# Softmax sums of an attention kernel: laid out by DMAs and divided once a sequence, in place of transposes and a division per group

**Trace summary.** How to read it: one execution, slowest core, us unless ns; L and a number is a source line. 1 busy time by engine, 2 the same in 40 slices (tenths; PEclk the granted TensorE clock), 3 DMA queues, 4 the chain that set the end, 5 groups by cost and what they waited for, 6 DMA issues and landing times.

```text
span 186.1 us, 2683 instructions; the slowest of 8 cores (182.8 to 186.1 us)
## 1 busy us (share of the span) xinstructions
PE 174.6 (94%) x872; PEld 109.1 (59%) x872; DVE 116.4 (63%) x244; ACT 102.0 (55%) x203; POOL 96.8 (52%) x105
## 2 busy tenths in 40 slices
PE   5896999998995999999999999999999999998993
PEld 2375888885861566656554464747474747463542
DVE  1588678799363344637652079888888886885112
ACT  3356755533550211335412087888787876979860
POOL 3249102200227999899999035858585854313000
PEclk9999999999997899999999999999999999999998
DMA  4899900183189778867782000000000001000001
GB/s 122 199 274 324 256 5 4 38 207 93 30 218 225 221 205 212 218 149 221 215 212 56 0 0 0 0 4 0 0 0 4 2 0 56 4 0 0 4 0 58
DMA packets 11798, 17.85 MB, mean 96 GB/s; under 512 B 1992, under 2 KB 5448, under 8 KB 11592
## 3 DMA queue, kind: packets, MB, share of 16 engines
q1 hardware_dynamic: 11688, 16.63, 33.7%
q0 software_dynamic: 96, 1.05, 2.7%
HBM read 13.87 MB, written 0.66 MB: 78 GB/s over the span
## 4 chain that ended last, share of the span: by engine, by line
PE 73%; DVE 6%; ACT 6%; POOL 5%; DMA 5%; issue 3%; SPq 1%; POOLq 0%; ACTq 0%; DVEq 0%
PE sums_ps L1018 16%; PE score_pair L1068 10%; PE quad L1047 10%; PE sums_ps L1095 9%; PE quad L949 4%; PE quad L951 4%; PE quad L950 4%; PE quad L1036 4%; DMA raw<-wt_rows 3%; PE score_pair L1140 3%; POOL passing L370 3%; PE misc_ps L945 2%; DVE hidden L745 2%; ACT hidden L557 2%; DMA wt_rows<-wt 1%
## 5 line engine op out<-in xcount | busy, mean ns | idle before, releaser
L557 ACT ACTIVATE hidden<-score_pair 128x512 f32<-128x512 f32 x76 | 42.7, 598 | 16.7 <-PE score_pair L1068 14.5
L380 POOL TENSOR_TENSOR hidden<-hidden,raw 128x512 f32<-128x512 f32 x32 | 40.4, 1306 | 4.1 <-DMA raw<-wt_rows 3.3
L462 ACT ACTIVATE hidden<-quad 128x512 f32<-128x512 f32 x34 | 20.3, 600 | 39.0 <-PE quad L951 39.0
L745 DVE TENSOR_TENSOR hidden<-quad,hidden 128x512 f32<-128x512 f32 x34 | 23.3, 689 | 26.5 <-PE quad L951 21.8
L1018 PE MATMUL sums_ps<-hidden,wd 128*128 128x512 f32 x68 | 33.6, 618 | 2.3 <-POOL hidden L380 2.3
L790 DVE TENSOR_REDUCE parts<-quad 128x4 f32<-128x1024 f32 x28 | 33.7, 1220 | 3.1 <-PE quad L1047 1.8
L424 POOL TENSOR_SCALAR_AFFINE_SELECT hidden<-hidden 128x512 f32<-128x512 f32 x28 | 17.8, 635 | 26.4 <-ACT hidden L557 26.2
L949 PE MATMUL quad<-xt_hi,gate_up 128*128 128x512 f32 x66 | 31.1, 472 | 0.2 <-DVE hidden L745 0.2
L1068 PE MATMUL score_pair<-gate_up,kq_rows 120*128 120x512 f32 (+1 forms) x76 | 30.3, 442 | 0.4 <-ACT gate_up L565 0.2
L407 POOL TENSOR_TENSOR gate_up<-kq_rows,const 128x512 fp32r<-128x512 f32 x24 | 24.4, 1040 | 6.4 <-PE quad L1036 6.4
L951 PE MATMUL quad<-xt_lo,gate_up 128*128 128x512 f32 x66 | 26.1, 395 | 0.0
(11 more groups left out here) (142 smaller groups left out, 197.9 us busy)
## 6 DMA issues: line engine op xcount, KB each, us to landing
raw<-wt_rows SPq DMA_DIRECT2D x32, 256.0 KB, 4.2
kq_rows<-kq_split SPq DMA_DIRECT2D x24, 128.0 KB, 2.6
wd<-in_wd SPq DMA_DIRECT2D x1, 1088.0 KB, 10.5
kq_rows<-in_fixed POOLq DMA_DIRECT2D x2, 512.0 KB, 6.1
raw<-in_wg SPq DMA_DIRECT2D x3, 256.0 KB, 6.7
raw<-in_wu SPq DMA_DIRECT2D x3, 256.0 KB, 8.5
x_rows<-in_x SPq DMA_DIRECT2D x2, 256.0 KB, 4.6
out<-result SPq DMA_DIRECT2D x1, 256.0 KB, 2.3
```

What stands on the lines that cost most here:

```text
L380: pool.tensor_tensor(slot, slot, spread[:, c % SPREAD_RING, r % CHUNK, :], ALU.mult).then_inc(weighted, 1)
L557: act.activation(weights[kb][:, :, qb * P:(qb + 1) * P], bank("score", n, p).rearrange("p (j q) -> p j q", j=PER), ACT.Exp).then_inc(score ...
L745: V.tensor_tensor(slot, up_ps[k % 2], slot, ALU.mult).then_inc(hidden_full, 1)
```

**Old kernel.**

| what | before |
| --- | --- |
| time, median of 3 (lowest to highest) | 187.5 us (186.95 to 187.58) |
| time of the profiled execution | 187.79 us |
| its span on the slowest core | 186.1 us (cores: 182.8 to 186.1) |
| TensorE busy | 174.6 us, 94% of the span |
| VectorE busy | 116.4 us, 63% |
| ScalarE busy | 102.0 us, 55% |
| GpSimd busy | 96.8 us, 52% |
| TensorE on the chain that ended last | 73% of the span |
| copy of turned heads, first sequence, on the chain | 0.60 us, from 152.26 us |
| DMA, issue to landing (median): a fill of `kq_rows` | 2.6 us |
| DMA, issue to landing (median): half of the result | 2.0 us |

**Task.**

```python
# B, S, D = 16, 512, 128; H, Dh = 16, 8
q, k, v = heads(xn @ Wq.T + bq), heads(xn @ Wk.T + bk), heads(xn @ Wv.T + bv)
scores = jnp.einsum('bhqd,bhkd->bhqk', q, k) / math.sqrt(Dh) + alibi
weights = softmax(where(causal, scores, -inf))
y = jnp.einsum('bhqk,bhkd->bhqd', weights, v)
attn = y.transpose(0, 2, 1, 3).reshape(B, S, D) @ Wo.T + bo
out = x + attn + ffn(xn)
```

**Change tried.** The ones beside the values now take 8 columns for each head, so that a head's 8 sums and 8 equal copies of its denominator come out on neighbouring partitions. `sums_t` has two buffers. After each group but the last, 4 DMAs copy the denominators to `divisor_t` and 4 copy the sums to `heads_t`, both laid out as the projection wants them, so that nothing is transposed. VectorE inverts a whole sequence's denominators at once (128 x 512) and multiplies once. For the first sequence this stands in groups 4 and 5 of 0 to 7, and the projection in group 6. For the second it covers 3 groups (96 partitions) behind the maxima of the last; half of the DMAs of group 6 are issued by GpSimd. The last group's denominators are spread over 32 partitions each by a matmul with a 0/1 matrix (`pick`), inverted in halves (128 x 256), and its projection adds onto that of the other three. Masks, `wo`, `wo_last` and `pick` are loaded at other places than before, and part of the fill of `values` stands later in GpSimd's program.

```diff
-        VALUES = TILES * HEADS * (DH + 1)
-        values = held("values", [P, B, VALUES + 32])
+        wv, bv = held("wv", [D, D]), held("bv", [P, D])
+
+        VALUES = TILES * HEADS * 2 * DH
+        values = held("values", [P, B, VALUES + BLOCK - 2 * DH])
...
+        sums_t, heads_t, divisor_t = [[hidden[:, 2 * w + n, :] for n in range(2)] for w in range(3)]
+        raw_masks = hidden[:, HIDDEN_RING - 1, 0:2 * P]
+        last_heads, last_divisor = hidden[:, 6, :], hidden[:, 7, :]
...
+        DIVIDE_AT, PROJECT_AT = (GROUPS, GROUPS + 1), GROUPS + 2
...
+        half_divisor_ps = [quad[:, 0, 0:HALF * P], misc_ps[:, 0:HALF * P]]
         half_project_ps = [quad[:, 2 + h, HALF * P:] for h in range(2)]
+
+        def place_divisors(engine, n, js, placed):
+
+            b, g = divmod(n, GROUPS)
+            for j in js:
+                to, at = g * BLOCK + j * DH, j * BLOCK + DH
+                engine.dma_start(divisor_t[b][to:to + DH, :], sums_t[n % 2][at:at + DH, :]).then_inc(placed, 16)
+
+        def place_heads(engine, n, js, placed):
+
+            b, g = divmod(n, GROUPS)
+            for j in js:
+                to, at = g * BLOCK + j * DH, j * BLOCK
+                engine.dma_start(heads_t[b][to:to + DH, :], sums_t[n % 2][at:at + DH, :]).then_inc(placed, 16)
...
+            for n in range(NG - 1):
+                b, g = divmod(n, GROUPS)
+                sp.wait_ge(sums_moved, n + 1)
+                if n == 0:
+
+                    for dst, name in ((wo[:, :], "wo"), (wo_last[:, :], "wo_last"), (pick[:, :], "pick")):
+                        sp.dma_start(dst, dram[name]).then_inc(late_in, 16)
+                if n < NG - 2:
+                    place_divisors(sp, n, range(PER), divisors_placed[n % 2])
+                    place_heads(sp, n, range(PER), heads_placed[n % 2])
+                else:
+                    place_divisors(sp, n, range(0, HALF), divisors_placed[n % 2])
+                    place_heads(sp, n, range(0, HALF), heads_placed[n % 2])
+                    sp.wait_ge(misc_free, MISC_FREE["project", 0])
+                    sp.dma_start(dram["out"][:, 0:TILES, :], result[:, :, :]).then_inc(result_out, 16)
...
+            pool.wait_ge(sums_moved, NG - 1)
+            place_divisors(pool, NG - 2, range(HALF, PER), last_placed[0])
+            place_heads(pool, NG - 2, range(HALF, PER), last_placed[1])
...
             def move_sums(n):
                 act.wait_ge(multiplied, (n + 1) * TILES)
-                if n:
-
-                    act.wait_ge(misc_full, MISC_READY["sums", n - 1])
-                act.copy(sums_t[:, :], sums_ps[:, :]).then_inc(sums_moved, 1)
+                if n >= 2:
+
+                    act.wait_ge(divisors_placed[n % 2], n // 2 * PER * 16)
+                    act.wait_ge(heads_placed[n % 2], n // 2 * PER * 16)
+                act.copy(sums_t[n % 2], sums_ps[:, :]).then_inc(sums_moved, 1)
 
             def half_moves(h):
 
                 _, columns = half(h)
                 act.wait_ge(multiplied, (NG - 1) * TILES + (h + 1) * HALF)
-                act.wait_ge(misc_full, MISC_READY["sums", NG - 2])
-                act.copy(sums_t[:, columns], half_sums_ps[h]).then_inc(sums_moved, 1)
+                if h == 0:
+
+                    act.wait_ge(divisors_placed[1], (NG - 1) // 2 * PER * 16)
+                    act.wait_ge(heads_placed[1], (NG - 1) // 2 * PER * 16)
+                act.copy(sums_t[1][:, columns], half_sums_ps[h]).then_inc(sums_moved, 1)
...
-                act.wait_ge(half_heads, h + 1)
-                act.copy(heads_t[:, columns], half_heads_ps[h]).then_inc(half_heads_moved, 1)
...
-            def divide(n):
-                b, g = divmod(n, GROUPS)
-                dve.wait_ge(misc_full, MISC_READY["sums", n])
-                if g == 0 and b:
-
-                    dve.wait_ge(misc_full, MISC_READY["heads", b - 1])
-                turned = misc_ps[:, :].rearrange("p (t h r) -> p t h r", t=TILES, r=32)
-                V.reciprocal(divisor[:, :, :], turned[:, :, :, DH]).then_inc(has_divisor, 1)
-                dve.wait_ge(has_divisor, n + 1)
-                out = heads_out[:, :, g * BLOCK:(g + 1) * BLOCK].rearrange("p t (h d) -> p t h d", d=DH)
-                V.tensor_tensor(out, turned[:, :, :, 0:DH], divisor[:, :, :].unsqueeze(3).to_broadcast([P, TILES, PER, DH]), ALU.mult).then_inc(misc_free, 1)
+            def invert_sums(b):
+
+                groups = GROUPS if b < B - 1 else GROUPS - 1
+                for n in range(2):
+                    dve.wait_ge(divisors_placed[n], (b * GROUPS + groups + 1 - n) // 2 * PER * 16 - (HALF * 16 if b and n == 0 else 0))
+                if b:
+                    dve.wait_ge(last_placed[0], HALF * 16)
+                rows = slice(0, groups * BLOCK)
+                V.reciprocal(divisor_t[b][rows, :], divisor_t[b][rows, :]).then_inc(has_divisor, 1)
+
+            def divide_heads(b):
+                groups = GROUPS if b < B - 1 else GROUPS - 1
+                dve.wait_ge(has_divisor, b + 1)
+                for n in range(2):
+                    dve.wait_ge(heads_placed[n], (b * GROUPS + groups + 1 - n) // 2 * PER * 16 - (HALF * 16 if b and n == 0 else 0))
+                if b:
+                    dve.wait_ge(last_placed[1], HALF * 16)
+                rows = slice(0, groups * BLOCK)
+                V.tensor_tensor(heads_t[b][rows, :], heads_t[b][rows, :], divisor_t[b][rows, :], ALU.mult).then_inc(has_heads, 1)
...
             def half_divide(h):
-                tiles, _ = half(h)
-                dve.wait_ge(half_turned, h + 1)
-
-                dve.wait_ge(misc_free, MISC_FREE["sums", NG - 2])
-                turned = half_turned_ps[h].rearrange("p (t h r) -> p t h r", t=HALF, r=32)
-                part = divisor[:, tiles.start:tiles.stop, :]
-                V.reciprocal(part, turned[:, :, :, DH]).then_inc(has_divisor, 1)
-                dve.wait_ge(has_divisor, NG + h)
-                out = heads_out[:, tiles.start:tiles.stop, D - BLOCK:].rearrange("p t (h d) -> p t h d", d=DH)
-                V.tensor_tensor(out, turned[:, :, :, 0:DH], part.unsqueeze(3).to_broadcast([P, HALF, PER, DH]), ALU.mult).then_inc(half_divided, 1)
+                _, columns = half(h)
+                dve.wait_ge(half_spread, h + 1)
+                V.reciprocal(last_divisor[:, columns], half_divisor_ps[h]).then_inc(half_divisor, 1)
+                dve.wait_ge(half_divisor, h + 1)
+                V.tensor_tensor(last_heads[:, columns], sums_t[1][:, columns], last_divisor[:, columns], ALU.mult).then_inc(half_divided, 1)
...
                 maximum(n + 1, 4)
-                if n:
-                    divide(n - 1)
-                else:
+                if n == 0:
                     add_ffn(1)
+                if n == DIVIDE_AT[1]:
+                    divide_heads(0)
+                if n == PROJECT_AT:
+                    add_up(0)
                 split_maxima(n + 1)
                 if n + 2 < NG:
                     maximum(n + 2, 0)
...
                 if n + 2 < NG:
                     maximum(n + 2, 1)
                     maximum(n + 2, 2)
-                if n and n % GROUPS == 0:
-                    add_up(n // GROUPS - 1)
-            divide(NG - 2)
+                if n == DIVIDE_AT[0]:
+                    invert_sums(0)
+            invert_sums(B - 1)
+            divide_heads(B - 1)
             for h in range(2):
...
-            def turn_sums(n):
-                pe.wait_ge(sums_moved, n + 1)
-                take_misc("sums", n)
-                turn(lambda i: sums_t[:, tile(i)])
-
-            def turn_heads(b):
-                pe.wait_ge(misc_free, MISC_FREE["sums", (b + 1) * GROUPS - 1])
-                take_misc("heads", b)
-                turn(lambda i: heads_out[:, i, :])
-
             def project_output(b):
-                pe.wait_ge(misc_free, MISC_FREE["heads", b])
+                pe.wait_ge(late_in, 3 * 16)
+                pe.wait_ge(has_heads, b + 1)
                 take_misc("project", b)
                 for i in range(TILES):
-                    last = pe.matmul(misc_ps[:, tile(i)], heads_t[:, tile(i)], wo[:, :], start=True, stop=True)
+                    last = pe.matmul(misc_ps[:, tile(i)], heads_t[b][:, tile(i)], wo[:, :], start=True, stop=True)
                 last.then_inc(misc_full, 1)
 
-            def half_turn_sums(h):
+            def half_spread_sums(h):
+
+                _, columns = half(h)
                 pe.wait_ge(sums_moved, NG + h)
+                pe.matmul(half_divisor_ps[h], pick[:, :], sums_t[1][:, columns], start=True, stop=True).then_inc(half_spread, 1)
+
+            def half_project_rest(h):
+
                 tiles, _ = half(h)
+                rows = slice(0, D - BLOCK)
+                pe.wait_ge(has_heads, B)
                 for i in tiles:
-                    last = pe.transpose(half_turned_ps[h][:, tile(i - tiles.start)], sums_t[:, tile(i)], ident)
-                last.then_inc(half_turned, 1)
-
```

(101 more changed lines are left out.)

**Predicted.** TensorE was taken to set the pace from about 113 to 158 us. The last group starting 1 to 1.3 us earlier (gain less stall) against an end 2.7 us longer gave 2.7 - 1.2 = +1.5 us: 188.8 us, range 185.8 to 191.0.

**After the run.** New time over old: 1.0308, so slower.

The kernel became slower: 193.66 us median (193.12 lowest) against 187.54 us, a ratio of 1.0308 with a 95% interval of 1.0257 to 1.0358. The profiled execution took 193.75 us, with a span of 192.0 us on the slowest core, where before it was 187.79 and 186.1. One of the change's four executions took 207.54 us, with the cores of one die at a clock of 0.81 to 0.84; medians here are of all executions, ratios and intervals of those without such a slow die.

A forecast was written before the change was run, and what follows sets the result against it.

The forecast's parts named there:

- the gain: On TensorE's chain: six turns of sums (2.6 us), the heads' turn (0.60) and its copy (0.60) go, close to 4 us at best.
- The price of the reciprocal: On VectorE: 5.1 ns for each more element, estimated 2.7 us for 512 elements and 1.4 us for 256.
- The stall: Between two maxima, the first sequence's reciprocal holds the next maxima back until TensorE wants their banks: an estimated 2.7 us.
- The end: After group 7's sums move, the path becomes a chain on VectorE: some 11.9 us where it was 9.2, 2.7 us more.
- The time if the reciprocal ran at the addition's pace: At 0.7 us for 512, nothing stalls, the turns' 4 us stay won, the end is shorter: near 183 us; faster's chance 0.25.

**Why the prediction was wrong: the gain was put too large, by a wait behind it, and the costs too small.**

The main cause of the slowdown is the width of VectorE's reciprocals. Two of 512 and two of 256 elements a partition replaced seven of 16 and two of 8. With every wide reciprocal exchanged for a two-tensor operation, and all else of the change kept, the kernel took 185.42 us against 193.66 with them; the kernel before took 187.54, and 188.02 when it was run again beside it.

The forecast, 188.8 us, set a gain of close to 4 us in TensorE's work against two costs of VectorE's wide reciprocals, 2.7 us each. Slower was right, and so were the two places of the cost. The step that failed most is the gain: it was 1.8 us. Both costs were put too small (3.3 and 3.9 us measured), and the fall of TensorE's clock behind a wait was put at nothing.

- **The price of the reciprocal: 5.1 ns for each more element, so 2.7 us for 512 and 1.4 for 256.** Too low. The slope from 8 and 16 elements gave the direction, and taken as it stands it makes 2.8 and 1.5 us; the wide ones took 3.35 and 1.75 us, 6.2 ns for each element from 256 to 512. The Trainium skill says in "VectorE: DVE Perf Modes", section "First, the fixed hardware budget", that the reciprocal is an iterative division on two of the eight ALU slices, with a repeat count of 8, where an addition needs one slice; the trace agrees in kind, at 6.2 ns an element against 1.0 for a multiply.
- **The stall: the first sequence's reciprocal holds the next maxima back and TensorE with them, 2.7 us.** Right in place, but the size came near by two errors that partly cancel. TensorE waited 2.09 us for a bank of maxima behind it. With that one reciprocal taken away the stretch over the two next groups went from 22.38 to 19.10 us, so it cost 3.3 us on the slowest core. On the three cores whose clock stayed at 1.00, the group with the stall took 11.60 to 11.63 us, where it took 12.66 on the slowest core and 9.38 to 9.41 with that reciprocal taken away. So the wait alone is about 2.2 us, less than forecast though the reciprocal was longer, and about 1.1 us is the half clock that came after it, which the prediction did not count.
- **The end: it becomes a chain on VectorE and 2.7 us longer.** Right in kind; it was 3.86 us longer (9.25 to 13.11). The three reciprocals there were 0.65 + 2 x 0.35 = 1.35 us dearer than forecast, the last projection ran at half clock (1.24 us where its like before took 0.73), and the denominators landed 0.5 us earlier than estimated. With these reciprocals taken away the tail took 9.23 us.
- **The gain: six turns of a group's sums, the turn of the heads and the copy that TensorE waits for are gone, close to 4 us.** This is the largest miss: it won 1.8 us. The stretch over four groups (from the move of group 0's sums to that of group 4's) shrank by 2.37 us, and 0.58 us of that came back over the next two groups (19.10 against 18.52 us, with two-tensor operations in place of the wide reciprocals), 0.45 of it in the group to which the projection moved. TensorE was busy for 9.27 of 9.27 us of a group, but by the trace a turn that is gone does not move the work behind it by its own length, as TensorE then waits for ScalarE; no run tests this by itself. The chain of one group before:

```profile
127.61 0.28 PE score_pair L1068
127.89 0.44 PE misc_ps L945 x4
128.33 0.24 PE score_pair L1068
128.56 0.46 PE quad L1047 x2
129.02 0.23 PE score_pair L1068
129.25 0.00 issue
129.25 0.50 PE score_pair L1068
```

The chain of the same place in a group after:

```profile
128.08 0.76 PE score_pair L1102 x2
128.84 0.46 PE quad L1081 x2
129.30 0.79 PE score_pair L1102 x2
```

Without the 0.44 us turn the four score matmuls take 0.76 + 0.79 = 1.55 us where they took 0.28 + 0.24 + 0.23 + 0.50 = 1.25: 0.30 us of the 0.44 is spent on the scores again. The waits of that group name the releaser. Before (us in total, times, longest):

```profile
PEld score_pair L1068 <- ACT hidden L557: 0.6, 2, 0.4
```

After:

```profile
PEld score_pair L1102 <- ACT hidden L587: 1.0, 4, 0.3
```

ScalarE's exponentials hand the two score banks back, 0.6 us each, and four follow one another without a gap at this place. Before, in ScalarE's timeline:

```profile
127.99 2.46 ACT L557 ACTIVATE hidden<-score_pair 128x512 f32<-128x512 f32 x4 [0.16 <-PE score_pair L1068]
```

After:

```profile
128.45 2.33 ACT L587 ACTIVATE hidden<-score_pair 128x512 f32<-128x512 f32 x4 [0.16 <-PE score_pair L1102]
```

These four shortened by only 0.13 us. So a group went from 9.27 to 9.12 us, 0.15 us and not 0.44. The group with the heads' turn, their copy and the projection went from 11.07 to 9.12; as the projection makes the group to which it moved 0.60 us longer than an undisturbed one (9.72), the heads' turn and copy won about the 1.2 us that were forecast for them. The miss lies in the six turns.

- **The time if the reciprocal ran at the addition's pace: near 183 us.** With operations of two tensors in the place of all four wide reciprocals the kernel took 185.42. The gap has the same reason: the turns were worth less, and the tail kept its length (9.22 us): its chain then goes through the last half's matmuls, the move of its sums (0.38 us) and 2.5 us of spreading and projecting matmuls, and no longer through VectorE but for the last addition.

The sum, by the slowest core's trace: forecast +1.5 us; then 2.1 us less gain (1.8 in place of 3.9), 0.6 us more stall (3.3 in place of 2.7), 1.2 us more tail (3.9 in place of 2.7), and 0.6 us at the start, which was not forecast: 6.0 us, against 5.94 found. No run ties the last 0.6 us to the change: the cores reached the move of group 0's sums between 112.87 and 117.74 us in that execution, and between 113.88 and 117.15 before.

**What to carry to other kernels.**

Before a small operation is gathered into few wide ones, read its time at two widths, one of them near the new one (8 and 16 elements gave a slope of 5.1 ns here): a reciprocal grew by 6.2 ns for each element of a partition and took the same for 96 partitions as for 128, so that laying the denominators out along the free axis, eight copies of each, cost more (3.3 us in the middle and 3.9 at the end) than the transposes that went had won (1.8 us). A long operation on an engine with a little slack in each group was paid as a stall of the engine that waits for its banks, and on five of the eight cores again as a lower clock behind it. Work taken from an engine that is busy all the time may be won only as far as the next releaser allows: look at which wait stands right behind the work that goes.

**What the runs showed of the hardware that was not expected.**

- After TensorE had waited 2.09 us it ran 3.2 us at 1.2 GHz on the slowest core. In the same execution all eight cores waited 2.06 to 2.09 us there. Five took 12.65 to 12.78 us for that group, at a mean clock of 0.87; three took 11.60 to 11.63, and their clock stayed at 1.00.
- A DMA of 16 KB within SBUF occupied SyncE's queue for about 0.65 us to issue, 2.6 us for four; two issues by GpSimd took 1.0 to 1.1 us. The denominators of group 6, the last that go by DMA, landed 3.0 us after they were moved.
- At the start the clock fell in different places. In the change TensorE idled 1.9 us ahead of its first input and then ran at 0.50 from 8 to 18 us on the slowest core; with the longer first fill that stretch was at 1.00 on all cores, and four had a mean of 0.72 between 18 and 24 us.
